# Second norm's scale moved past the up products, in a fused vision tower on eight cores

## The diff under test

The second norm's input is the layer's scaled, gained output plus the residual; its centring is linear, so it is taken by a matrix. The residual goes through `centring` straight into transposed form, and the last out_proj's output is gained and centred per token in VectorE (`centd`) and multiplied with the last layer's `rdiag` on top of it. The result, centred but not scaled by the second norm, is copied as `hT` (large half by ScalarE, small half by VectorE). The second norm's scale `hrstd` is applied later: in the bias step, in the exponent of the gate, and in `hpad`. The last out_proj is made twice, into psO's first 64 partitions and into psB's last 64. The dummy products before `hT` go from 13 to 1, and those before the logits from 2 to 1. The logits stand after the first pair's `up_rest`.

```diff
-BUSY = dict(tok=12, tok_T=1, x_proj=0, norm=(2, 2, 3), in_proj=0, hT=13, logits=2)
+BUSY = dict(tok=12, tok_T=1, x_proj=0, norm=(2, 2, 3), in_proj=0, hT=1, logits=1)
...
+        res_tok, out_again = psB[NTOK:, 1, 0:D], psB[NTOK:, 0, 0:D]
+        hT_in = (psZ[:, 0:NTOK], psX2[:, 0:NTOK])
...
                         mm = pe.matmul(psO[0:NTOK, 0:D], yg[:, c, :], outw_sb[:, l, c, :],
-                                       start=(c == 0), stop=(c == C - 1))
+                                       start=(c == 0), stop=(c == C - 1), skip_group_check=True)
+                        if l == LAYERS - 1:
+                            mm = pe.matmul(out_again, yg[:, c, :], outw_sb[:, l, c, :], start=(c == 0), stop=(c == C - 1),
+                                           skip_group_check=True)
...
+                def residual_centred():
+                    pe.wait_ge(centring_set, 4)
+                    for j, cols in ((1, slice(DA, DA + 2 * DB)), (0, slice(0, DA))):
+                        for k in range(2):
+                            pe.matmul(hT_in[j], centring[:, k, cols], xTb[:, k, :], start=(k == 0), stop=False,
+                                      skip_group_check=True)
+                def norm_centred():
+                    pe.wait_ge(rdiag_done, LAYERS)
+                    for i, (j, cols) in enumerate(((1, slice(DA, DA + 2 * DB)), (0, slice(0, DA)))):
+                        pe.wait_ge(centd_done, i + 1)
+                        pe.matmul(hT_in[j], centd[NTOK:, cols], rdiag[NTOK:, :], start=False, stop=True,
+                                  skip_group_check=True).then_inc(hT_mm, 1)
...
+                    if l == LAYERS - 1:
+                        residual_transposes()
                     out_proj(l)
                     if l == LAYERS - 1:
-                        residual_transposes()
+                        residual_centred()
...
                 keep_busy(BUSY["hT"])
-                pe.wait_ge(h_done, 1)
-                pe.wait_ge(rdiag_done, LAYERS)
-                pe.matmul(psO[:, 256:256 + NTOK], hcent[:, 0:DA], rdiag[:, :], start=True, stop=True)
...
+                norm_centred()
...
-                up_proj(0)
+                up_rest(0)
+                logits()
+                halves(up_main, 0)
                 up_proj(1)
...
-                norm_diag(LN1)
-                act.activation(rstd[:, :], lnv[:, :], ACT.Exp, scale=-0.5).then_inc(rstd_done, 1)
+                act.wait_ge(hT_mm, 2)
+                act.activation(hT[:, 0, :].rearrange("p (o n) -> p o n", o=2),
+                               hT_in[0].unsqueeze(1).to_broadcast([128, 2, NTOK]), ACT.Copy).then_inc(hT_done, 1)
+                act.wait_ge(rstd_done, 1)
+                log_variance(LN1, 1.0, eps_col[NTOK:, :])
+                act.wait_ge(lnv_done, LN1 + 1)
+                for o in range(2):
+                    act.activation(hrstd[o * NTOK:(o + 1) * NTOK, :], lnv[NTOK:, :], ACT.Exp, scale=-0.5).then_inc(hrstd_done, 1)
+                act.wait_ge(hrstd_done, 2)
                 act.wait_ge(gap_done, 1)
-                act.activation(egap[:, :], gap[:, :], ACT.Exp).then_inc(egap_done, 1)
+                act.activation(egap[:, :], gap[:, :], ACT.Exp, scale=hrstd[:, :]).then_inc(egap_done, 1)
...
+                def centre_last():
+                    dve.wait_ge(ld_g, 16)
+                    dve.wait_ge(out_mm, LAYERS)
+                    dve.scalar_tensor_tensor(gained[NTOK:, :], out_again, ROOT_SCALE / D, gtok_sb[NTOK:, :], ALU.mult, ALU.mult,
+                                             accum_out=gmean[NTOK:, :]).then_inc(gained_done, 1)
+                    dve.wait_ge(gained_done, 1)
+                    for dst, src in ((centd[NTOK:, DA:].rearrange("p (o n) -> p o n", o=2),
+                                      gained[NTOK:, DA:].unsqueeze(1).to_broadcast([NTOK, 2, DB])),
+                                     (centd[NTOK:, 0:DA], gained[NTOK:, 0:DA])):
+                        dve.tensor_scalar(dst, src, float(D), gmean[NTOK:, :], ALU.mult, ALU.subtract).then_inc(centd_done, 1)
...
+                dve.wait_ge(hT_mm, 1)
+                dve.tensor_copy(hT[:, 1, :].rearrange("p (o n) -> p o n", o=2),
+                                hT_in[1].unsqueeze(1).to_broadcast([128, 2, NTOK])).then_inc(hT_rest, 1)
...
-                    dve.tensor_tensor(hb[:, p % 2, cols], up_bank[p % 2][half][:, 0:HALF], bi_sb[:, p, cols],
-                                      ALU.add).then_inc(biased, 1)
+                    dve.scalar_tensor_tensor(hb[:, p % 2, cols], up_bank[p % 2][half][:, 0:HALF], hrstd[:, :], bi_sb[:, p, cols],
+                                             ALU.mult, ALU.add).then_inc(biased, 1)
...
+                def centring_matrix():
+                    pool.memset(centring[:, :, :], -1.0 / D).then_inc(centring_set, 1)
...
+                    if l == 2:
+                        centring_matrix()
```

More of the change, by code:

```diff
@@ L129, in tower_program @@
         lngb_sb = sb("lngb_sb", [DK, LAYERS, 2, 2])
-        gtok_sb = sb("gtok_sb", [NTOK, D])
+        gtok_sb = sb("gtok_sb", [128, D])
         gain_sb = sb("gain_sb", [NTOK, D])
         mask_sb = sb("mask_sb", [128, 2], u32)
+        centring = sb("centring", [DK, 2, DA + 2 * DB])
         inw_sb = sb("inw_sb", [DK, 2, 2, 2 * DI])
@@ L178, in stat @@
             return s - LAYERS + 1
-        bst = sb("bst", [NTOK, 6])
+        bst = sb("bst", [128, 6])
         wsum, wmean = sb("wsum", [128, C]), sb("wmean", [128, C])
         squares, ssq = sb("squares", [NTOK, D]), sb("ssq", [NTOK, 1])
[L182 to L185, removed]
+        mv = sb("mv", [128, 2])
+        lnv = sb("lnv", [128, 1])
+        rstd = sb("rstd", [128, 1])
+        hrstd = sb("hrstd", [128, 1])
+        rdiag = sb("rdiag", [128, NTOK])
         cent = sb("cent", [NTOK, D])
-        xtok = sb("xtok", [NTOK, D])
+        gained, gmean = sb("gained", [128, D]), sb("gmean", [128, 1])
+        centd = sb("centd", [128, DA + 2 * DB])
+        xtok = sb("xtok", [128, D])
         hpad = sb("hpad", [128, D])
-        hcent = sb("hcent", [NTOK, D + DB])
         hT = sb("hT", [128, 2, 2 * NTOK])
@@ L284, in tower_program @@
         cent_done, xtok_done = sem("cent_done"), sem("xtok_done")
-        res_mm, h_done, hT_mm, hT_done = sem("res_mm"), sem("h_done"), sem("hT_mm"), sem("hT_done")
+        res_mm, hT_mm, hT_done, hT_rest = sem("res_mm"), sem("hT_mm"), sem("hT_done"), sem("hT_rest")
+        centring_set, gained_done, centd_done, hrstd_done = sem("centring_set"), sem("gained_done"), sem("centd_done"), sem("hrstd_done")
         hpad_done = sem("hpad_done")
@@ L333, in _ @@
                     else:
-                        sp.dma_start(gtok_sb[:, :], gtok).then_inc(ld_g, 16)
+                        sp.dma_start(gtok_sb[NTOK:, :], gtok).then_inc(ld_g, 16)
                 sp.dma_start(wra_sb[0:DK, :], wr[:, 0, :]).then_inc(ld_ffn, 16)
@@ L512, in norm_out @@
                     for k in range(2):
-                        pe.matmul(nT[k], cent[:, k * DK:(k + 1) * DK], rdiag[:, :], start=False, stop=True,
+                        pe.matmul(nT[k], cent[:, k * DK:(k + 1) * DK], rdiag[0:NTOK, :], start=False, stop=True,
                                   skip_group_check=True).then_inc(nT_mm, 1)
@@ L519, in residual_transposes @@
                     for k in range(2):
-                        mm = pe.transpose(psZ[0:NTOK, k * DK:(k + 1) * DK], xTb[:, k, :], ident[0:DK, 0:DK])
+                        mm = pe.matmul(res_tok[:, k * DK:(k + 1) * DK], xTb[:, k, :], ident[0:DK, 0:DK], start=True, stop=True,
+                                       skip_group_check=True)
                     mm.then_inc(res_mm, 1)
+                def residual_centred():
[3 more added lines that the diff above has]
+                            pe.matmul(hT_in[j], centring[:, k, cols], xTb[:, k, :], start=(k == 0), stop=False,
+                                      skip_group_check=True)
+                def norm_centred():
[4 more added lines that the diff above has]
+                                  skip_group_check=True).then_inc(hT_mm, 1)
                 def keep_busy(n, bank=psY):
@@ L567, in _, with logits @@
                 keep_busy(BUSY["hT"])
-                pe.wait_ge(h_done, 1)
-                pe.wait_ge(rdiag_done, LAYERS)
-                pe.matmul(psO[:, 256:256 + NTOK], hcent[:, 0:DA], rdiag[:, :], start=True, stop=True)
-                pe.wait_ge(h_done, 2)
-                pe.matmul(psO[:, 256 + NTOK:256 + 2 * NTOK], hcent[:, DA:D + DB], rdiag[:, :], start=True,
-                          stop=True).then_inc(hT_mm, 1)
-                keep_busy(BUSY["logits"])
[L577 to L580, removed]
+                norm_centred()
+                keep_busy(BUSY["logits"])
+                def logits():
+                    pe.wait_ge(hT_done, 1)
+                    pe.wait_ge(hT_rest, 1)
+                    pe.wait_ge(ld_ffn, LDFFN)
```

(80 more changed lines are left out.)

## What the kernel has to compute

```python
h = patches @ W.T + b                          # 16 tokens of 192 per image
for l in range(4):                             # the tower's layers
    residual = x
    h = _mamba_layer(x, ...)                   # ends in y @ out_proj_w[l].T
    x = _layernorm(h, ln_g[l], ln_b[l]) + residual
h = _layernorm(h + x)                          # "the second norm": (x - mean) * rstd
# 8 experts, top 2 of router_logits = h @ Wr.T
logits = h @ Wr.T
topk_vals, topk_idx = top_k(logits, 2); w = softmax(topk_vals)
e = gelu(h @ Wi[e].T + bi[e]) @ Wo[e].T + bo[e]
out = _layernorm(h + sum_k w[k] * e[topk_idx[k]])
```

## The kernel as it stood

| what | value |
|---|---|
| time, median of 3 runs | 122.83 us (122.32 to 123.12) |
| the profiled execution's own time | 122.36 us |
| its span on the slowest core | 120.3 us (cores 119.3 to 120.3) |
| TensorE busy | 107.3 us, 89% |
| VectorE, ScalarE, GpSimd busy | 80.5, 69.7, 50.6 us |
| last out_proj products, start and length | 88.48 us, 1.16 us |
| first up product starts | 94.61 us |
| last product of the experts starts | 115.75 us |

### Profiler output for the unedited kernel

One profiled execution on the slowest core, in us unless ns is written; L12 is line 12 of the kernel. 1 busy time (PEld: TensorE's weight loads), 2 busy tenths in 40 slices (PEclk: granted clock), 3 DMA queues, 4 the chain that ended last, 5 costly groups with the idle time before them and its releaser, 6 DMA issues.

```text
span 120.3 us, 2603 instructions; the slowest of 8 cores (119.3 to 120.3 us)
## 1 busy us (share of the span) xinstructions
PE 107.3 (89%) x908; PEld 80.0 (66%) x908; DVE 80.5 (67%) x220; ACT 69.7 (58%) x188; POOL 50.6 (42%) x67
## 2 busy tenths in 40 slices
PE   6989978988997898997989889798989999999960
PEld 2349857875886787596788669688854424747830
DVE  5727879973749997483999627699915589634121
ACT  0454789924679990658997076899413345428010
POOL 5002299874139981415998061799600000000000
PEclk9999999999999999999999999999999999999995
DMA  3899999100029999999999999999700000000000
GB/s 97 204 219 186 246 253 222 32 0 3 5 57 275 228 207 204 264 255 264 222 259 269 219 241 212 222 231 225 194 8 0 5 0 0 0 5 0 0 0 16
DMA packets 8068, 16.70 MB, mean 139 GB/s; under 512 B 1948, under 2 KB 4440, under 8 KB 8056
## 3 DMA queue, kind: packets, MB, share of 16 engines
q1 hardware_dynamic: 7112, 16.19, 58.0%
q10 hardware_dynamic: 944, 0.35, 1.4%
HBM read 16.49 MB, written 0.05 MB: 137 GB/s over the span
## 4 chain that ended last, share of the span: by engine, by line
PE 49%; issue 14%; POOL 12%; DVE 8%; ACT 7%; DMA 5%; ACTq 2%; POOLq 0%
PE psY L480 19%; PE psY L615 7%; DMA selc<-in_sel_dram 5%; DVE acc L819 5%; POOL dtA L1097 4%; PE psO L489 4%; POOL hs L1106 3%; PE psY L526 3%; POOL Bd L1089 3%; PE psB L595 2%; PE psC L595 2%; PE psC L375 2%; POOL xd L1133 2%; ACT dA L697 2%; PE psX L606 2%
## 5 line engine op out<-in xcount | busy, mean ns | idle before, releaser
L480 PE MATMUL psY<-hs,ident 128*128 128x192 f32 x128 | 23.2, 334 | 1.7 <-POOL hs L1106 1.6
L480 PEld LDWEIGHTS psY<-hs,ident 128*128 128x128 f32 x128 | 20.4, 189 | 4.0 <-POOL hs L1106 3.6
L1106 POOL TENSOR_TENSOR hs<-hs,Cb 128x384 f32<-128x384 f32 x20 | 19.5, 998 | 1.4 <-DVE hs L867 1.4
L691 ACT ACTIVATE dA<-dt,na_sb 128x60 f32<-128x60 f32 x72 | 17.7, 329 | 0.0
L1097 POOL TENSOR_TENSOR dtA<-dt,na_sb 128x384 f32<-128x384 f32 x20 | 16.7, 862 | 0.2
L526 PE MATMUL psY<-zeros 128*128 128x512 bf16 x35 | 10.8, 450 | 1.0 <-DVE zeros L927 1.0
L711 ACT ACTIVATE squares<-psO 64x192 f32<-64x192 f32 x4 | 1.3, 324 | 16.1 <-PE psO L489 16.1
L697 ACT ACTIVATE dA<-dtA 128x360 f32<-128x360 f32 x20 | 10.0, 502 | 0.4
L615 PE MATMUL psY<-wo_sb,hs 128*64 128x192 f32 x96 | 8.5, 329 | 0.0
L773 ACT ACTIVATE dA<-hb 128x384 f32<-128x384 f32 x8 | 4.1, 522 | 6.4 <-DVE hb L1008 6.2
L867 DVE TENSOR_TENSOR_SCAN hs<-dA,psX 128x384 f32<-128x384 f32 x8 | 7.5, 940 | 0.0
(11 more groups left out here) (173 smaller groups left out, 233.9 us busy)
## 6 DMA issues: line engine op xcount, KB each, us to landing
wo_sb<-in_wo_dram SPq DMA_DIRECT2D x8, 576.0 KB, 17.5
wia_sb<-in_wi_dram SPq DMA_DIRECT2D x8, 288.0 KB, 15.4
inw_sb<-in_in_w_dram SPq DMA_DIRECT2D x3, 576.0 KB, 5.9
bi_sb<-in_bi_dram SPq DMA_DIRECT2D x2, 768.0 KB
wib_sb<-in_wi_dram SPq DMA_DIRECT2D x16, 96.0 KB, 15.8
outw_sb<-in_out_w_dram SPq DMA_DIRECT2D x4, 288.0 KB, 5.1
xpw_sb<-in_xp_w_dram SPq DMA_DIRECT2D x4, 192.0 KB
wia_sb<-in_wi_dram SPq DMA_DIRECT2D x8, 96.0 KB, 15.4
```

Source lines behind the costliest of these rows:

```text
L480: mm = pe.matmul(y_in, ident[:, :], by_state(unit(hs, i), i)[:, :, n, :], start=False, stop=last, skip_group_check=True)
L691: a = act.activation(seqs(by_state(unit(dA, i), i)[:, c, n, :])[:, :, 1:T], seqs(dt[:, c, :])[:, :, 1:T], ACT.Exp, scale=na_sb[:, l, c, U0 ...
L1106: pool.tensor_tensor(by_state(unit(hs, i), i), by_state(unit(hs, i), i), Cb[:, U0[i]:U0[i] + n, :].unsqueeze(1).to_broadcast([128, C, n, N ...
```

## Expected

TensorE was taken to set the end, with a gapless run of real products from 94.00 us. Starting it 2.4 us earlier, less 0.2 to 0.3 us, gave about 2.2 us: 120.6 us, range 119.9 to 121.7.

## Timing with the edit

New time over old: 0.9867, so faster.

The changed kernel takes 121.08 us, median of 4 runs (120.72 to 121.39); the kernel before took 122.81 us (122.32 to 123.12) beside it. The ratio is 0.9867 with a 95% interval of 0.9838 to 0.9896, or 1.6 us less (1.3 to 2.0). The profiled execution took 120.72 us with a span of 118.6 us. Medians are of all executions, while ratios leave out those in which part of the chip ran slower at a lower granted clock, so a ratio can differ a little from the quotient of the medians.

What follows compares the result with a forecast made beforehand.

Steps and rivals of the forecast that it cites:

- the main mechanism: Ahead of the up products: the second norm's statistics, centring and scale leave the path, so products start 2.4 us earlier.
- the thirteen dummies: TensorE before 94.00 us: dummy products only cover the second norm's hand-over, done by VectorE and ScalarE.
- The start of the products: Behind the copied small half of the hidden: real products start at 91.6 us instead of 94.00, 2.4 us earlier.
- What is given back: First pair's biased hidden waits for the new scale and VectorE's gate chain: 0.1 to 0.2 us of TensorE stall.
- The way to slower: First two pairs' products: without dummies TensorE idles, its clock halves, 4.5 us more, making 125.1 us; slower: 0.05.
- The second out_proj: Last layer on TensorE: it goes to other columns and waits for yg like the first, at most 0.1 us.
- The centring matrix: On GpSimd: it falls in a wait in layer 2; no cost was charged.

Runs made afterwards that it cites:

- the last two experiments: Against the changed kernel: logits products put back ahead of the first pair's up_rest, ratio 0.9874; VectorE's gained output made to wait for ScalarE's squares, ratio 0.9911.

## Looking back

### Why the prediction was right, and which terms missed

The forecast was 120.6 us (119.9 to 121.7), faster by over 1% with 0.86; measured were 121.08 us and a ratio of 0.9867. Direction and range held, and so did the main mechanism, work taken off the path ahead of the experts. Two terms of the sum were mis-sized, both too kindly: the forecast gain was 2.2 us, the measured one 1.5 to 1.6.

**What made the kernel faster.** The main cause is the work that left the path between the last out_proj and the first real product of the experts. That distance fell from 5.49 to 3.38 us on every core, 2.11 us. With the second norm's sum and statistics put back ahead of the products, and enough dummy products to hold the clock, it was 4.61 us: these steps are worth 1.23 us. The other 0.88 us are read from the traces and not tested one by one. Of them 0.62 us lie ahead of the two products that make the transposed hidden, mostly the second norm's own ln and diagonal: behind finished statistics, TensorE's product came 0.91 us later in the kernel before (91.92 to 92.83 us) but 0.09 us later when the diagonal came from the last layer's variance, while the statistics themselves ended 0.2 us later. The last 0.26 us lie behind the products, where one copy of both halves, started 0.67 us after the products, became two, the first of them started 0.44 us after. Letting VectorE read a second copy of out_proj's output while ScalarE squared the first is worth 0.16 us; with VectorE made to wait for the squares the distance was 3.54 us. That is a part of the 2.11 us and not added to the others.

**The path was TensorE's only behind the wait, not in it.** The forecast took the thirteen dummies ahead of the second norm's products as filling, and that was right. In the kernel before, with only the dummies cut, the first real product didn't come earlier: the second norm's products started 4.34 to 4.36 us after out_proj's on all eight cores (4.35 before), and the whole distance stayed at 5.49 us on the five cores whose clock held until then. So fewer dummies weren't the gain; they could go because the wait went.

**The start of the products: forecast 2.4 us earlier, measured 2.11 us.** The failed step is "the first product ends at about 91.2 and the copied small half at 91.6. The run of products can start there". Its own terms give more: a diagonal at 90.9 us, a product of 0.40 and a copy of 0.42 make 91.7 us without any hand-over. In the changed kernel the copy took 0.29 us and ended at 91.46 us, with the last out_proj 0.25 us earlier than before, which is 91.71 us on the forecast's scale. Then the one dummy product left behind the two norm products held TensorE until 91.68 us. The forecast counted no cost for that dummy; by these rows it is up to 0.2 us, and no run took it out. On the slowest core the first real product came 2.32 us earlier (91.68 against 94.00 us), which looks like the forecast's 2.4; but 0.25 us of it is the scatter of the layers ahead, so that nearness is luck.

**What is given back: forecast 0.1 to 0.2 us of stall, measured 0.62 us.** The distance from the first real product to the end of the first pair's transposes rose from 6.15 to 6.77 us. The forecast held that the run of products stays without gaps and only starts earlier. It named the right chain, VectorE's gate work ahead of the first bias, but read the 0.4 us by which that bias is late as nearly covered by the second pair's products. The bias started some 0.66 us behind its product: at 94.51 us, against an end at about 93.85, estimated as 93.13 plus half of the 1.44 us that the eight products took (some 0.1 us in the kernel before, by the same estimate). The second pair's products cover that only until the first pair's transposes, whose input runs through bias, GELU and gating one after the other. TensorE stood still twice: the first set of transposes started 0.41 us after the product ahead of it (0.15 in the kernel before), the second 0.69 us after the first (0.39 before, so at 97.83 us when it could have gone on at about 97.5).

The cause is mainly the order: the logits now stand right before the large half's products and not one set of up products ahead. With the logits put first again this distance was 6.35 us on seven cores, 0.42 less; 0.11 of it was lost again on a longer wait for ScalarE's copy, and one core's clock fell, so that the time was the same (ratio 0.9874). With the scale left out of the bias step it was 6.64 us: the scale in the bias step costs 0.13 us. The remaining 0.07 us isn't attributed. The wait for the scale costs nothing in the changed kernel, since VectorE issues the bias behind the gate weight, which started at 94.43 us, and the scale was there at 93.38. With the logits first it does cost: there the gate's exponent waited 0.49 us from its input (92.58 us) to its start (93.07 us), for the scale that ended at 93.04 us.

**The way to slower: real, but not in this kernel.** The forecast gave a fall of the clock a price of 4.5 us. In the changed kernel the granted clock stayed at 1.00 (2.4 GHz) from the last out_proj to the end of the first pair's transposes on all cores of the profiled execution. The kernel before with the dummies cut fell to 0.50 (1.2 GHz) on all cores after idling for 2.7 us, and took 125.04 us against 122.85 us, 2.2 us more. The price of 4.5 us was for two whole pairs of up products at half clock; here the clock was back within three to seven microseconds, and out_proj to last product took 1.6 to 2.6 us longer. The changed kernel with the statistics put back and no added dummies waited 1.29 us and fell on six of eight cores, 125.01 us; with five more dummies the clock held. The Trainium skill, page "TensorE: Matmul & The Clock Gate", section "What's actually happening", says that activity releases the throttle, and lists two states, 1.2 and 2.4 GHz. The traces agree on the two levels, with 1.00 and 0.50 and mixtures only where a window spans a change, and dummy products did hold the clock in both kernels that had the longer wait; for one core's fall without a wait, see the end.

**The second out_proj: at most 0.1 us, measured 0.04 us.** Six products took 1.20 us from the first start to the last end (88.23 to 89.43 us) where three took 1.16. The Trainium skill, same page, "Part 3: Packing small matmuls — row/col tiling", says that products in different tiles of the array overlap; the trace agrees, the pairs starting 0.01 to 0.04 us apart.

**Sum.** 2.11 less 0.62 is 1.49 us, inside the measured 1.3 to 2.0 us. Everything from the first pair's transposes to the last product is neutral, 16.16 us in all kernels, and so is the tail, 1.72 us from the last product to the end of the final norm in both. The centring matrix, which GpSimd writes from 65.8 to 67.8 us, cost nothing that shows: the last out_proj starts no later than before.

### What to carry to other kernels

When dummy products fill a wait, find first what the wait is for: cutting them alone cost 2.2 us here, while shortening the wait gained 2.11 us on the path and made them unneeded. After a norm is taken off the path by linearity, look for the chain that is now closest: the order of logits, small half's and large half's up products had been hiding VectorE's gate work, and giving it up cost 0.42 us of the gain, or 0.31 net of the wait for ScalarE's copy. That is read from the traces of seven cores; the times didn't show it. Look also at what the late chain stands behind: the first bias needs its product (about 93.85 us) and the scale (93.38 us), and it started at 94.51 us, behind the gate weight in VectorE's program order. Moving it ahead of the gate work is the obvious next trial; no run made it. Read distances on each core between two fixed products; they repeated to 0.03 us where times of the slowest core moved by half a microsecond and more.

### What the runs showed of the hardware

One execution can have cores at both clock levels for the same program and nearly the same wait. With a wait of 1.28 to 1.29 us in the middle, cores 3 and 6 kept 1.00 while six others fell to 0.50 within three microseconds of the start of the products behind it, and lost 0.9 to 2.6 us in the first pairs (one of them 0.64 us more ahead of them). With five more dummy products in that wait none fell. In the kernel with the logits first, seven cores kept it and core 1 lost 1.4 us, though TensorE had idled for only 0.02 and 0.05 us in the two microseconds ahead (windows from 90 to 92 us), as on other cores that kept it; what set that core apart stays open. In two of that kernel's four executions core 1 had a mean clock of 0.986, while no core of the changed kernel's four was under 0.989; so few executions don't settle whether the order has a part in it. The kernel before has such cores too: in 5 of its 19 executions beside the last two experiments one core had a mean clock of 0.958 to 0.982, and all others 0.989 or more.

A per-partition scale costs on both engines: the 128x1 exponent took 0.20 us without and 0.30 us with a scale operand. The Trainium skill, page "ScalarE: Activation LUTs", section "What ACT_TABLE_LOAD costs", puts each `[128,1]` pointer operand at about 93 ns; the traces agree, with 0.10 us. On VectorE the 128x384 bias step went from 0.56 to 0.62 us.
